# A tile's query and key products and scores moved into the slot of its values, ahead of the turned inner layer; one slot less in a fused stage

### Which function is being tuned?

```python
def _layernorm(x, g, b): ...
def _mha(x, wqs, wks, wvs, pw, pb, g, b):           # L1_attn, windows of 32 tokens
    q = jnp.einsum('mld,hdk->mhlk', x, wqs)
    k = jnp.einsum('mld,hdk->mhlk', x, wks)
    v = jnp.einsum('mld,hdv->mhlv', x, wvs)
    scores = jnp.einsum('mhqk,mhsk->mhqs', q, k) / jnp.sqrt(jnp.asarray(dk, x.dtype))
    attn = jax.nn.softmax(scores, axis=-1)
    out = jnp.einsum('mhqs,mhsv->mhqv', attn, v) - v
    m, h, l, dv = out.shape
    out = out.transpose(0, 2, 1, 3).reshape(m, l, h * dv)
    out = out @ pw + pb
    return _layernorm(out + x, g, b)
...
def _L0_ffn_ref(x, w_gate, w_up, w_down):           # linear layers on 4-bit rounded values
    gate = fp4_linear(x, w_gate)
    y = fp4_linear(x, w_up)
    h = jax.nn.silu(gate) * y
    return fp4_linear(h, w_down)
...
x = L0_attn_x                                        # (2, 2048, 128)
x = x + _L0_attn_ref(_layernorm(x, axis=-1), ...)
x = x + _L0_ffn_ref(_layernorm(x, axis=-1), L0_ffn_w_gate, L0_ffn_w_up, L0_ffn_w_down)
x = x + _L1_attn_ref(_layernorm(x, axis=-1), L1_attn_la_wqs, L1_attn_la_wks, ...)
x = x + _L1_ffn_ref(_layernorm(x, axis=-1), L1_ffn_Wqkv, ...)   # six layers of rotary window attention
return x
```

### What does the change do?

The features and the scores of tile t move from slot t + 1 into slot t, where its values are computed; attend moves from slot t + 2 to t + 1 and the output product from t + 3 to t + 2. With them go the copies on ScalarE, the exponentials, sums, maxima and sums of the output. The loop has 22 slots in place of 23. On TensorE `values` and `scores` now stand ahead of `turns`, the transposes of the rounded inner layer; before, `turns` came first. The waits are shifted by one tile with their users; `scores` still waits for the copy of the next tile's tokens (`x_s` of t + 1), which VectorE makes in the same slot.

```diff
--- before.py
+++ after.py
@@ -1139,7 +1139,7 @@
 
         def slots():
 
-            for s in range(NT + 3 + LAG):
+            for s in range(NT + 2 + LAG):
                 yield s - LAG, (s // 2 if s % 2 == 0 else -1), (s // 2 if s % 2 else -1)
 
         @block.tensor
@@ -1148,7 +1148,7 @@
 
                 pe.wait_ge(normed, upto(t // CT))
                 pe.wait_ge(x_s, upto(t - 1))
-                pe.wait_ge(shifted, upto(min(t - 3, NT - 1)))
+                pe.wait_ge(shifted, upto(t - 2))
                 nc.tensor.transpose(x_bank, E[:, t, :], const["ident"][:, :]).then_inc(x_T, 1)
 
             def features(t, c):
@@ -1168,7 +1168,7 @@
                 pe.wait_ge(t_sb, upto(t, 4))
 
                 pe.wait_ge(shifted, upto(t - 1))
-                pe.wait_ge(x_s, upto(min(t + 2, NT - 1)))
+                pe.wait_ge(x_s, upto(min(t + 1, NT - 1)))
                 pe.wait_ge(y_sb, upto(t - 2))
                 for i in range(HP):
                     for q in range(WPT):
@@ -1182,7 +1182,7 @@
             def attend(t):
                 pe.wait_ge(banded, upto(t))
 
-                pe.wait_ge(v_sb, upto(min(t + 2, NT - 1), 2))
+                pe.wait_ge(v_sb, upto(min(t + 1, NT - 1), 2))
                 pe.wait_ge(o_sb, upto(t - 1))
                 for i in range(HP):
                     for r in range(2):
@@ -1196,8 +1196,8 @@
                 if t == 0:
                     pe.wait_ge(weights_in, 16 * len(first))
 
-                pe.wait_ge(o_sb, upto(t - 3))
-                if t < 3:
+                pe.wait_ge(o_sb, upto(t - 2))
+                if t < 2:
                     pe.wait_ge(v_sb, upto(t - 1, 2))
                 for c in range(2):
                     nc.tensor.matmul(pO[:, c, :], xs[:, t % 2, :], w["wv"][:, c * 512:(c + 1) * 512],
@@ -1264,31 +1264,30 @@
                 rows = of.shape[0]
                 nc.tensor.transpose(pF[0:m, n % 2, 0:rows], of, const["ident"][0:rows, 0:rows]).then_inc(w_ps, 1)
             for t, even, odd in slots():
-                now, one, two, three = (has(t - i, NT) for i in range(4))
-                if one:
-                    features(t - 1, 0)
-                    features(t - 1, 1)
+                now, one, two = (has(t - i, NT) for i in range(3))
+                if now:
+                    features(t, 0)
+                    features(t, 1)
                 if has(odd, NCH):
                     gates(odd)
-                if three:
-                    project(t - 3)
-                if one:
-                    features(t - 1, 2)
-                    features(t - 1, 3)
+                if two:
+                    project(t - 2)
+                if now:
+                    features(t, 2)
+                    features(t, 3)
                 if has(t + 1, NT):
                     x_transpose(t + 1)
                 if has(odd, NCH):
                     ups(odd)
+                if now:
+                    values(t)
+                    scores(t)
                 if has(even - 1, NCH):
                     turns(even - 1)
-                if now:
-                    values(t)
                 if one:
-                    scores(t - 1)
+                    attend(t - 1)
                 if has(even, NCH):
                     turn_x(even)
-                if two:
-                    attend(t - 2)
                 if has(even - 1, NCH):
                     downs(even - 1)
 
@@ -1377,39 +1376,39 @@
             nc.scalar.preload_act_table_set("natural_log_exp_and_others")
             root_x(0)
             for t, even, odd in slots():
-                now, one, two = (has(t - i, NT) for i in range(3))
-                if one:
-                    copies(t - 1, 0)
-                    copies(t - 1, 1)
+                now, one = (has(t - i, NT) for i in range(2))
+                if now:
+                    copies(t, 0)
+                    copies(t, 1)
                 if has(odd - 1, NCH):
                     root_n(odd - 1)
                 if odd >= 0 and has(odd + 1, NCH):
                     root_x(odd + 1)
                 if has(odd, NCH):
                     silu(odd)
-                if one:
-                    copies(t - 1, 2)
-                    copies(t - 1, 3)
+                if now:
+                    copies(t, 2)
+                    copies(t, 3)
                 if has(even, NCH):
                     signs_of_x(even)
                 if even == 0:
                     for n, to in enumerate(weights_T):
                         act.wait_ge(w_ps, n + 1)
                         nc.scalar.copy(to, pF[0:to.shape[0], n % 2, 0:to.shape[1]]).then_inc(w_sb, 1)
-                if two:
-                    make_band(t - 2)
+                if one:
+                    make_band(t - 1)
                 if now:
                     v_copies(t)
                 if has(even - 1, NCH):
                     hidden_T(even - 1)
                 if has(odd, NCH):
                     signs_of_h(odd)
-                if one:
-                    probabilities(t - 1)
+                if now:
+                    probabilities(t)
                 if has(even, NCH):
                     quants_T(even)
-                if two:
-                    o_copy(t - 2)
+                if one:
+                    o_copy(t - 1)
 
         @block.gpsimd
         def _(pool):
@@ -1437,8 +1436,8 @@
             for t, even, odd in slots():
                 if t == 0:
                     pool.wait_ge(weights_in, 16 * len(first))
-                if has(t - 2, NT):
-                    probabilities(t - 2)
+                if has(t - 1, NT):
+                    probabilities(t - 1)
                 if has(t, NT):
                     bias(t)
                 if has(even, NCH):
@@ -1543,9 +1542,9 @@
 
             tokens_moments(0)
             for t, even, odd in slots():
-                one, two, three = (has(t - i, NT) for i in range(1, 4))
-                if two:
-                    sums(t - 2)
+                now, one, two = (has(t - i, NT) for i in range(3))
+                if one:
+                    sums(t - 1)
                 if has(even - 1, NCH):
                     round_hidden(even - 1)
                 if has(odd - 1, NCH):
@@ -1558,18 +1557,18 @@
                     tokens_norm(even)
                 if has(odd - 1, NCH):
                     rows_norm(odd - 1)
+                if one:
+                    turn_probabilities(t - 1)
                 if two:
-                    turn_probabilities(t - 2)
-                if three:
-                    attention_sum(t - 3)
+                    attention_sum(t - 2)
                 if has(t + 1, NT):
                     x_copy(t + 1)
                 if has(even, NCH):
                     quantise_tokens(even)
                 if has(odd, NCH):
                     gated(odd)
-                if one:
-                    maximum(t - 1)
+                if now:
+                    maximum(t)
 
 
 def row(a, n=P):
```

### Where does the old version spend its time?

The page is one execution under the profiler, slowest core; times in us unless marked ns, Lnnn a source line. Parts: engine busy times, 40 slices in busy tenths (PEclk is TensorE's granted clock), DMA queues, the critical chain, the costliest instruction groups (busy, mean ns, idle before and its releaser), DMA issues. The chain is left out here.

```text
span 1853.3 us, 53767 instructions; the slowest of 8 cores (1838.8 to 1853.3 us)
## 1 busy us (share of the span) xinstructions
PE 1610.1 (87%) x22173; PEld 1000.5 (54%) x22173; DVE 1409.1 (76%) x2270; ACT 1427.9 (77%) x2655; POOL 590.4 (32%) x844
## 2 busy tenths in 40 slices
PE   4799999999999983687886699748999999999996
PEld 2233333333333342576775478534777776777775
DVE  6899999999999956777642545447787887888872
ACT  3599999999999983476754367525898998998985
POOL 1000000000000001222221400037687786877870
PEclk8799999999999996899998899969999999999997
DMA  4400010010000005000002210011010101110000
GB/s 116 137 2 2 1 37 2 2 37 1 2 2 2 2 1 150 2 2 2 2 2 49 63 17 7 7 44 26 12 41 14 39 24 39 25 50 14 2 2 8
DMA packets 62243, 45.95 MB, mean 25 GB/s; under 512 B 27172, under 2 KB 57320, under 8 KB 61232
## 3 DMA queue, kind: packets, MB, share of 16 engines
q1 hardware_dynamic: 60416, 41.73, 8.2%
q10 hardware_dynamic: 1584, 0.79, 0.2%
HBM read 34.31 MB, written 8.19 MB: 23 GB/s over the span
## 5 line engine op out<-in xcount | busy, mean ns | idle before, releaser
L896 DVE TENSOR_REDUCE fa_mxb<-fa_pM 128x2 f32<-128x1024 f32 x512 | 587.7, 1216 | 23.3 <-PE fa_pM L767 23.2
L884 ACT ACTIVATE fa_pexp<-fa_pS 128x512 f32<-128x512 f32 x1024 | 546.3, 596 | 38.2 <-PE fa_pS L809 20.3
L823 PE MATMUL fa_pO<-fa_pexp,A_vst 128*32 128x256 f32 x4096 | 329.9, 391 | 7.0 <-ACT fa_oS L873 5.4
L809 PE MATMUL fa_pS<-A_qst,A_kst 51*128 51x256 bf16 x2048 | 274.8, 274 | 2.6 <-ACT A_qst L861 2.3
L767 PE MATMUL fa_pM<-A_kst,A_qst 51*128 51x512 bf16 x1024 | 251.4, 389 | 20.9 <-DVE fa_mxb L896 7.2
L809 PEld LDWEIGHTS fa_pS<-A_qst,A_kst 51*128 51x128 bf16 x2048 | 94.2, 95 | 227.9 <-ACT fa_pexp L884 186.1
L706 POOL CAST fa_mpart<-fa_mx 128x8 bf16<-128x8 f32 x32 | 6.3, 198 | 573.0 <-DVE fa_mx L900 573.0
L2469 POOL TENSOR_TENSOR D_qc<-D_qc,D_qs 128x256 f32<-128x256 f32 x256 | 178.0, 728 | 3.4 <-DVE D_ss L2369 3.2
L823 PEld LDWEIGHTS fa_pO<-fa_pexp,A_vst 128*32 128x32 f32 x4096 | 83.3, 108 | 133.4 <-issue 77.4
L2095 PE MATMUL D_pj<-D_wqk,D_xs 128*128 128x512 f32 x256 | 141.1, 640 | 5.3 <-DVE D_xs L2356 3.0
L2504 POOL TENSOR_TENSOR D_qn<-D_qc,D_rn 128x512 f32<-128x512 f32 x128 | 129.4, 1042 | 0.2 <-POOL D_qc L2469 0.2
(11 more groups left out here) (298 smaller groups left out, 3211.9 us busy)
## 6 DMA issues: line engine op xcount, KB each, us to landing
D_wqk<-L_ffn_Wqkv SPq DMA_DIRECT2D x6, 1024.0 KB, 6.2
stack_parts<-A_parts SPq DMA_DIRECT2D x24, 192.0 KB, 3.4
D_wv<-L_ffn_Wqkv SPq DMA_DIRECT2D x6, 512.0 KB, 7.0
D_wo<-L_ffn_Wo SPq DMA_DIRECT2D x6, 512.0 KB, 3.9
A_qst<-stack_parts SPq DMA_DIRECT2D x12, 192.0 KB
A_kst<-stack_parts SPq DMA_DIRECT2D x12, 192.0 KB
D_w<-L_ffn_W SPq DMA_DIRECT2D x6, 341.0 KB
stack_parts<-A_parts SPq DMA_DIRECT2D x24, 64.0 KB, 1.8
```

The costliest lines, as they stand in the source:

```text
L809: last = nc.tensor.matmul(score_bank(i)[:, half * QS:(half + 1) * QS], kst[rows, par, j // 2, keys], qst[rows, par, j // 2, q0:q0 + QS], s ...
L823: last = nc.tensor.matmul(pO[32 * j:32 * j + 32, to], vst[:, n // NQ % 2, 2 * kt + half, j, :], pe_[:, kt % 2, j, cols], start=(kt == 0 an ...
L884: nc.scalar.activation(pe_[:, kt % 2, j, :], score_bank(place["scores", n, kt, j]), ACT.Exp, scale=float(HD0) ** -0.5).then_inc(e_sb, 1)
L896: nc.vector.tensor_reduce(mxb[:, n % 2, qt, 2 * jj:2 * jj + 2, kb], pair_bank(i), AX.X, ALU.max).then_inc(max_sb, 1)
```

### What were the times without the change?

| what | value |
|---|---|
| median of 3 runs | 1857.69 us (1857.4 to 1946.61) |
| the profiled execution's own time | 1855.08 us |
| its span, slowest core | 1853.3 us (cores 1838.8 to 1853.3) |
| PE busy | 1610.1 us (87%) |
| PEld busy | 1000.5 us (54%) |
| DVE busy | 1409.1 us (76%) |
| ACT busy | 1427.9 us (77%) |
| POOL busy | 590.4 us (32%) |

### Did it help?

About level: a run takes 0.49% less time than it did.

The changed kernel took 1848.84 us (median of 6 runs) against 1857.66 us for the kernel before on the same chips; the ratio is 0.9951, 95% interval [0.9938, 0.9965], or 9 us less. The forecast was 1849 us.

The account below looks back on a forecast made before the run. The prediction held middle pairs at 32.5 us by TensorE's waits for VectorE, so only the ends counted: 10.8 us gained less 2.5 us at the start, about 8.3 us, from 1857.7 to 1849.4; forecast 1849 us, range 1842 to 1857.

Parts of the forecast that it names:

- The lost slot: End of the pass, where attention runs alone: one slot less, 986.93 less 976.17, a gain of 10.8 us.
- two scores of the end: The times 976.17 and 986.93 us where attention runs alone, whose distance was taken as the 10.8 us gain.
- The fill at the start: Slots 4 to 6 take up attention one slot earlier; maximum, exponential and first attend cost 2 to 3 us back.
- the pair of slots keeps its 32.5 us: Middle of the 16-tile stage: TensorE's wait moves from turns to scores, meets again at the tokens' product; no gain.
- the wait for the hidden layer: Even slot, TensorE waits 3.02 us for VectorE's rounded hidden layer ahead of turns; values fill it, scores still wait.
- nothing new would be lost in the middle: Middle pairs: they keep 32.5 us, and the forecast sum of 10.8 - 2.5 us has no loss term for them.
- the forecast sum of 8.3 us: Whole kernel: 10.8 us gained at the end less 2.5 us at the start, from 1857.7 to 1849.4 us.
- The way to a slower kernel: Eight pairs: later turns arrive behind ScalarE's value copies, each losing 1.5 us; 12 against 8.3 us gives about 1861 us.

### Why the time was forecast rightly, and which steps were not

A pair is the time from one downs product of the feed-forward (which follows the transposes of its rounded hidden layer, "turns") to the next, two slots later; the pass has seven. "Attend" is the product of probabilities and values of the attention. The tokens are the rounded tokens of the next chunk, which TensorE transposes ahead of the downs.

The main cause of the gain is the slot that is gone at the end of the fused pass, where attention runs alone. From the last downs product of the feed-forward to the end of the pass the kernel took 61.2 us before and 50.2 us after (mean of the eight cores), and with the shift by one slot alone, TensorE's old order kept, the kernel took 1847.47 us against 1857.39 (ratio 0.9954 [0.9937, 0.997]), the whole gain of the change (0.9951).

- **The lost slot, forecast at 10.8 us from two scores of the end: right.** It measured 11.0 us.
- **The fill at the start, forecast at 2 to 3 us: about right with the whole change, too much for the shift.** The first two pairs took 57.2 us before, 58.8 with the shift alone (1.6 us more) and 60.3 with the whole change (3.1 more). The second half comes with the new order: in the first pair its turns were interrupted for 1.64 to 2.12 us on every core, and its early groups ran in part at half clock (on core 5 the downs at 756.19 us took 2.77 us in place of 1.50). So the 3.1 us have two causes, and the prediction named one.
- **That the pair of slots keeps its 32.5 us: wrong.** The step that failed is the reading of the new order. The prediction let the wait for the hidden layer move and had everything meet again at the tokens' product, with attend behind it. The diff puts attend ahead of the tokens' transposes, so most of its 2 us lie in what had been the wait for VectorE. The prediction's own times left room for that: turns that start at 843.6 us end at about 845.1, 1.2 us before the tokens' transposes at 846.34. Undisturbed pairs fell to about 31.0 us, three of them by 1.3 to 1.7 us. With the order of before put back, the same pairs were 32.5 us again.
- **That nothing new would be lost in the middle: also wrong, and it hid the first error.** Scores ahead of turns wait for VectorE's token copy, and then 128 short products run at once. In one of these groups TensorE stopped for 1.35 to 2.21 us in mid-group on every core, and the clock was at half speed beside it; the fifth pair rose from 32.5 to 34.5 us. With the new order put alone into the kernel before, the kernel took 1857.89 us (ratio 1.0008 [0.9997, 1.002]): its gain of 1.2 to 1.5 us in each of three pairs was met by a loss of 2.5 us in one pair and 1.4 in another. In the changed kernel pairs 3 to 7 together went from 160.4 to 158.4 us, so the two errors nearly cancel, and the forecast sum of 8.3 us held by luck there.
- **The way to a slower kernel, 1861 us through later turns holding up ScalarE: not what happened here.** In the middle of the pass the downs of the changed kernel start directly behind the tokens' transposes, without a wait for ScalarE. Another way to such a time is one move away. With the tokens' transposes put back ahead of attend and the rest of the change kept, the kernel took 1861.46 us (ratio 1.0018 [1.0004, 1.0031]), in large part through the clock: attend, behind the wait for the tokens, ran 3.22 us in place of 1.97, and the pair took 34.0 us. That this meets the 1861 us is chance.
- **The two moves of the order work against each other.** With turns put back ahead of values and scores, and attend left ahead of the tokens, the kernel took 1844.42 us (ratio 0.9932 [0.9909, 0.9956]); its seven pairs sum to 212.6 us against 218.7 in the changed kernel. So attend's place gives some 7 us of the pairs (212.6 against 219.5 with the shift alone), and values and scores ahead of turns take about 6 of them back. The two do not simply add: with the tokens ahead of attend, values and scores ahead of turns cost 12.4 us (231.9 against 219.5). In the kernel's time less of it is certain: against 1847.47 us with the shift alone (ratio 0.9954 [0.9937, 0.997]) it is 3 us, and the two intervals overlap.

What stays open is what holds TensorE in mid-group. The instruction stream is the likeliest, since the break stands behind the same product on all cores, moves with the program (121st in one kernel, 125th in another), and has no releaser. The traces' transfers agree: in the three kernels with scores ahead of turns, on every core, a 16 KB instruction transfer landed within the break, and TensorE went on 1.2 to 1.6 us after it. On core 5 of the changed kernel it started at 878.29 us and took 0.90 us, and the group went on at 880.75. The break in the turns of the first pair ended 1.3 to 1.6 us behind such a transfer too. Other such transfers passed without a break, as one at 847.90 us on that core, during turns, and no run moved the transfers alone: the cause is supported and not isolated. The Trainium skill, "Runtime: NRT & Kernel Launch", section "Instruction fetch mechanics", says that the sequencer streams a long program in blocks and that fetching is hidden because instructions are issued more slowly than the blocks are filled. If the stream is the cause, this trace does not agree for a group whose 128 weight loads and 128 products take 1.3 us at full speed.

### What carries over to other kernels?

A software pipeline whose last slots run one half alone pays a whole slot there: starting that half one slot earlier, in the fill where engines wait anyway, gave 11.0 us for 1.6 here. When a list of steps is reordered, follow each step between the two waits around it one by one in the diff; the one step that was passed over here (attend) was worth about 1.5 us a pair. Work moved in front of a wait gains only when it can run there: scores, which had to wait for another result of the same VectorE, stayed behind the wait here, and brought with them a break and a slow clock that the old order had covered.

### What did the runs show of the hardware?

- A group of 128 short products and 128 weight loads, 1.3 us at full speed, stopped in the middle for about 2 us on every core. It came directly behind a wait of 3.3 us; the other groups behind such waits in the pass ran through. In the kernels where values (four long products) ran in between, no such break was longer than 0.5 us in the stretch from 870 to 912 us.
- The clock fell to half (1.2 of 2.4 GHz) behind waits of some 3 us in all the kernels, but not behind each of them. What it costs depends on what stands there. On core 5 of the kernel before, the granted clock was 0.50 from 840 to 842 us, over turns and values, and the wait for the tokens behind them, 1.17 us, met it. In the next pair it stayed at 1.00 from 870 to 882 us, and that wait was 2.72 us. Both pairs took 32.5 us. The rows of the second, timeline of PE:

```profile
872.30 0.88 PE L1238 MATMUL fp_pF<-ident,fp_hq 128*128 128x128 f32 x6 [3.03 <-DVE fp_hq L1491]
...
878.84 0.44 PE L1249 MATMUL fp_pF<-ident,fp_xq 128*128 128x128 f32 x2 [2.72 <-DVE fp_xq L1470]
```

The windows of the changed kernel over the broken group, core 5 (us; then busy PE, PEld, DVE, ACT, POOL, PEclk, DMA share, GB/s):

```profile
876.00:880.00 4.00, 1.48 (x121) 1.37 (x121) 3.43 (x12) 3.82 (x8) 0.62 (x1) 0.63 0.01 4
880.00:882.00 2.00, 1.25 (x12) 1.18 (x13) 1.62 (x6) 0.38 (x2) 0.00 (x0) 0.50 0.04 8
882.00:884.00 2.00, 2.00 (x19) 1.64 (x19) 1.39 (x3) 1.56 (x5) 0.00 (x0) 0.53 0.00 0
884.00:886.00 2.00, 2.00 (x31) 1.83 (x26) 0.94 (x2) 0.62 (x3) 0.74 (x1) 1.00 0.00 0
```

Between 880 and 884 us turns and attend run at half clock with PE busy throughout the second half, and full clock is back at 884 us.
